# Side work of the preparation stage spread over twenty steps, and an in-place ReLU for two pairs at once between the sweeps

**Profile.** The page is one execution under the profiler, slowest core; times in us unless marked ns, Lnnn a source line. Parts: engine busy times, 40 slices in busy tenths (PEclk is TensorE's granted clock), DMA queues, the critical chain, the costliest instruction groups (busy, mean ns, idle before and its releaser), DMA issues. The chain is left out here.

```text
span 3933.8 us, 63262 instructions
## 1 busy us (share of the span) xinstructions
PE 3067.9 (78%) x14734; PEld 2072.3 (53%) x14734; DVE 1876.9 (48%) x5907; ACT 776.5 (20%) x2151; POOL 2807.4 (71%) x2819
## 2 busy tenths in 40 slices
PE   6788888888788887448777777777777777777778
PEld 5555656555565555225555555555555555554457
DVE  7444444444444444564444444444444444444443
ACT  4321221212212121251111111111111111111110
POOL 2677777777777777337777777777777777777771
PEclk9988989899998898657888888878887778788889
DMA  5433333333333333443333333333333333333335
GB/s 173 130 102 102 103 103 102 102 103 102 103 103 102 103 102 103 151 143 108 107 106 107 107 105 107 106 106 107 106 108 106 107 107 107 106 107 106 107 106 161
DMA packets 234571, 435.77 MB, mean 111 GB/s; under 512 B 89399, under 2 KB 140667, under 8 KB 234406
## 3 DMA queue, kind: packets, MB, share of 16 engines
q0 software_dynamic: 132672, 362.46, 31.3%
q1 hardware_dynamic: 95226, 66.48, 5.8%
q10 hardware_dynamic: 6636, 6.40, 0.5%
HBM read 402.49 MB, written 32.64 MB: 111 GB/s over the span
## 5 line engine op out<-in xcount | busy, mean ns | idle before, releaser
L1159 POOL DMA_INDIRECT rows<-h_tab,idx x1612 | 1609.4, 998 | 497.0 <-issue 438.1
L1190 PE MATMUL bank<-rows,work 128*128 128x256 f32 x3232 | 1081.9, 494 | 459.8 <-DMA rows<-h_tab,idx 457.2
L758 POOL DMA_INDIRECT rows<-g_tab,idx x1152 | 1129.3, 980 | 359.5 <-issue 349.1
L1190 PEld LDWEIGHTS bank<-rows,work 128*128 128x128 f32 x3232 | 763.2, 248 | 665.9 <-issue 535.4
L1255 DVE TENSOR_TENSOR scratch<-scratch,fc 128x256 f32<-128x256 f32 x406 | 173.7, 428 | 901.5 <-ACT scratch L1216 900.7
L779 PE MATMUL bank<-big,work 128*120 128x256 f32 x2254 | 533.8, 387 | 0.3
L779 PEld LDWEIGHTS bank<-big,work 128*120 128x120 f32 x2254 | 397.5, 183 | 67.0
L1226 ACT ACTIVATE work<-bank 128x64 f32<-128x64 f32 x404 | 90.5, 224 | 1612.9 <-PE bank L1190 1612.9
L769 PE MATMUL bank<-big 128*128 128x294 f32 x920 | 337.7, 494 | 59.2 <-DVE big L961 58.2
L1170 PE MATMUL bank<-scratch 40*128 40x256 f32 x812 | 321.9, 480 | 7.8 <-PEq L1462 7.3
L1247 DVE TENSOR_TENSOR work<-work,scratch 128x512 f32<-128x512 f32 x405 | 280.8, 693 | 72.7 <-DVE work L1241 72.7
(11 more groups left out here) (184 smaller groups left out, 2480.8 us busy)
## 6 DMA issues: line engine op xcount, KB each, us to landing
rows<-h_tab,idx POOLq DMA_INDIRECT x1612, 2.8
rows<-g_tab,idx POOLq DMA_INDIRECT x1152
scratch<-in_emb_rows SPq DMA_DIRECT2D x101, 80.0 KB
xh_tab<-rows SPq DMA_DIRECT2D x25, 256.0 KB, 2.2
g_tab<-big SPq DMA_DIRECT2D x25, 256.0 KB, 2.4
big<-xh_tab SPq DMA_DIRECT2D x5, 1280.0 KB, 14.2
x_tab<-rows SPq DMA_DIRECT2D x25, 256.0 KB, 2.1
h_tab<-rows SPq DMA_DIRECT2D x25, 256.0 KB, 2.2
```

Source lines behind the costliest of these rows:

```text
L758: pool.indirect_dma_start(out=m.rows[:, a, j, :], out_offset=None, in_=m.g_tab, in_offset=bass.IndirectOffsetOnAxis(ap=m.idx[:, q, J * a + ...
L1159: pool.indirect_dma_start(out=m.rows[:, a, j, :], out_offset=None, in_=m.h2_tab, in_offset=bass.IndirectOffsetOnAxis(ap=m.idx[:, q, J * a ...
L1190: last = nc.tensor.matmul(sums[b], m.sel[:, b, j, :, :].rearrange("p c n -> p (c n)"), m.rows[:, a, j, :], start=(j == 0), stop=(j == J - 1))
```

**Starting point.**

| what | before |
|---|---|
| median of 3 runs | 3931.99 us (3930.17 to 3934.01) |
| the profiled execution's own time | 3935.59 us |
| its span in the profile | 3933.8 us |
| busy: PE / DVE / ACT / POOL | 78% / 48% / 20% / 71% |
| preparation, first statistics of the first and of the last pair | 3.55 us and 113.91 us |
| between the sweeps, first ReLU and first work of sweep two | 1690.32 us and 1757.17 us |
| busy from 60 to 70 us: PE / DVE / ACT | 7.23 / 8.79 / 4.47 us |
| busy from 1730 to 1740 us: PE / DVE / ACT | 4.56 / 7.57 / 9.26 us |

**Task.**

```python
h = jnp.maximum(_layernorm(x, axis=-1), 0.0)
# inside the first layer:
agg = segment_sum(edge_weight[:, None] * h[src], dst)
y = relu(batchnorm((agg + eps * h) @ w1.T))       # sweep one
y = batchnorm((y @ w2.T) * deg_isqrt[:, None])    # second product
x = x + (relu(y) + h)                             # between the sweeps
h = jnp.maximum(_layernorm(x, axis=-1), 0.0)      # between the sweeps
# second layer: gather h[src], multiply, sum by dst  # sweep two
```

**Modification.** In `prepare` the side work keeps its instructions and its order, but its portions are placed at pair steps 1 to 10 and then at every second step, 12 to 20; the TensorE products that serve it move with it. DVE's 25 pair steps are all written out, where the last nine were in a loop of four with one behind it. In `between` the ReLU is written back into `agg3`, for two pairs at every even step (512 columns to an instruction, where it was 256 to each pair), in place of a double buffer; PE waits for it once in two pairs, and POOL clears that part of `agg3` only when the residual sums have been made.

```diff
+SPAN_STEP = 2 * DST_TILES + 2          # DST_TILES is 4
 ...
                 for k in range(DST_TILES):
-                    if at(i, k + 1):
+                    if at(i, 2 * k + 1):
...
-                    if at(i, k + 2):
+                    if at(i, 2 * k + 2):
...
-                    if at(i, k + 3):
+                    if at(i, 2 * k + 3):
...
-                if at(i, DST_TILES + 3):      # and + 4, + 5, + 6, + 7, + 8
+                if at(i, SPAN_STEP):          # and + 2, + 4, + 6, + 8, + 10
...
-            node_pairs(dve, step, peeled=16, unroll=4)
+            for i in range(PAIRS):
+                step(i, i % 4, i // 4, i < 2)
...
-                if at(i, DST_TILES + 6):      # PE
+                if at(i, SPAN_STEP + 6):
...
-                if at(i, DST_TILES + 3):      # PE
+                if at(i, SPAN_STEP + 1):
```

```diff
             def step(i, u, s, first):         # between, ACT
-                if not first:
-                    act.wait_ge(turned, i - 1)
-                    act.sem_inc(mark_a, 1)
-                for k in range(2):
-                    last = nc.scalar.activation(relu[:, u % 2, k, :], m.agg3[:, k, bass.ds(i * (2 * P), 2 * P)], ACT.Relu,
-                                                bias=m.shift[:, k:k + 1], scale=m.scale[:, k:k + 1])
-                last.then_inc(relu_ready, 1)
+                if u % 2 == 0:
+                    columns = bass.ds(i * (2 * P), 2 * P if at(i, PAIRS - 1) else 4 * P)
+                    for k in range(2):
+                        last = nc.scalar.activation(m.agg3[:, k, columns], m.agg3[:, k, columns], ACT.Relu,
+                                                    bias=m.shift[:, k:k + 1], scale=m.scale[:, k:k + 1])
+                    last.then_inc(relu_ready, 1)
                 if not (first or at(i, 2)):
                     norm(i - 3, (u - 3) % 4, None if at(i, 3, 4, 5, 6) else s - (u < 3))
                 if not first:
                     root(nc, m, act, var_ready, std_ready, i - 2, (u - 2) % 4)
...
             def step(i, b, s, first):         # between, PE
-                pe.wait_ge(relu_ready, i + 1)
+                if b == 0:
+                    pe.wait_ge(relu_ready, s + 1)
...
-                                                   relu[:, b, k, P * a:P * (a + 1)], m.ident[:, :])
+                                                   m.agg3[:, k, bass.ds(i * (2 * P) + P * a, P)], m.ident[:, :])
...
-            node_pairs(pe, step)
+            for i in range(PAIRS):
+                step(i, i % 2, i // 2, i < 2)
...
             for k in range(5):                # between, POOL
-                pool.wait_ge(relu_ready, (k + 1) * PAIRS // 5)
+                pool.wait_ge(x2_ready, (k + 1) * PAIRS // 5)
                 nc.gpsimd.memset(m.acc[:, 0:2, k * NPAD // 5:(k + 1) * NPAD // 5], 0.0)
-                pool.wait_ge(x2_ready, (k + 1) * PAIRS // 5)
```

More of the change, by code:

```diff
@@ L415, in aside @@
                     link(nc.vector.tensor_reduce(m.stacked[:, :].rearrange("p (s n) -> p s n", s=2), quarters, AX.X, ALU.add))
-                if at(i, DST_TILES + 4):
+                if at(i, SPAN_STEP + 2):
                     dve.wait_ge(small_in, 16 * 2)
@@ L431, in aside @@
                     link(nc.vector.tensor_copy(m.code[:, 0:ALL_CHUNKS], m.high_i))
-                if at(i, DST_TILES + 5):
+                if at(i, SPAN_STEP + 4):
                     dve.wait_ge(spread, 1)
@@ L465, in aside @@
                     windows(nc, m, link)
-                if at(i, DST_TILES + 7):
+                if at(i, SPAN_STEP + 8):
                     nc.vector.memset(m.base8_f[:, 0:CHUNKS], 0.0)
@@ L480, in aside @@
                     link(last)
-                if at(i, DST_TILES + 8):
+                if at(i, SPAN_STEP + 10):
                     link(nc.vector.tensor_scalar(m.thresh, m.thresh, m.spanmax[:, 0:1], None, ALU.is_le))
@@ L576, in step @@
                     transpose_g(i - 2, b, at(i, 2, 3))
-                if at(i, DST_TILES + 6):
+                if at(i, SPAN_STEP + 6):
                     pe.wait_ge(col_ready, 2)
@@ L1467, in between @@
         block = ctx.enter_context(nc.Block())
-        x2, h2, relu = m.tile_b, m.tile_a, m.y
+        x2, h2 = m.tile_b, m.tile_a
         early = (0, 1, 2, 3)
```

**Effect.** The kernel now needs 1.8% more time.

The changed kernel took 4005.44 us (median of 4 runs, 4000.21 to 4008.09) and the kernel before, run beside it, 3933.0 us: ratio 1.0177, 95% interval 1.0164 to 1.019. It is 72 us slower, far outside the range of the prediction.

What follows compares the result with a forecast made beforehand. DVE's side work and later waits were taken to bound the preparation, ACT the stage between the sweeps. About 5 us gained and 5 us lost gave 3932 - 5 + 5 = 3932 us, 3922 to 3942 in 8 of 10 cases.

Steps and rivals of the forecast that it cites:

- the range of the prediction: Whole kernel: 3922 to 3942 us in 8 of 10 cases, around a predicted 3932 us.
- Sum: 3932 - 5 + 5: Whole kernel: about 5 us gained in preparation and 5 us lost between the sweeps cancel, leaving 3932 us.
- Preparation, 5 us gained: Preparation: side work moved to where DVE idles makes 94.0 us of 99.0, about 5 us gained on the path.
- a bare step: Preparation: a pair step without side work, put at 2.47 us, the time of one right behind steps 2 to 12.
- the rival of stalls in written-out code: Preparation: DVE's stalls take half the gain; with a 1.8 us wide ReLU 6 to 9 us more; slower 0.2.
- Between the sweeps, 5 us lost: Between the sweeps: ACT sets the pace and idles over 1 us per two pairs; twelve turns lose about 5 us.
- The wide ReLU: Between the sweeps: one instruction for two pairs, estimated at 1.5 us against 2 x 1.08, saves fixed cost.
- the turn of two pairs: Between the sweeps, on ACT: 2.60 + 1.19 + 1.5 = 5.3 us, 0.4 more than before.
- GpSimd's later clearing: End of the stage between the sweeps: POOL's later clearing should stay under the last stores; no time given.

Runs made afterwards that it cites:

- run 23: No follow-up run: part of "345 instructions run 23 times", which says how often VectorE's loop in the first sweep runs; it has no measured time of its own.

**Why the prediction was wrong.**

**Main cause, missed altogether.** The prediction summed the two stages that the diff edits and took for granted that all other stages stay as they are ("Sum: 3932 - 5 + 5"). That step failed. Writing out VectorE's 25 preparation steps lengthened its program by 33 instructions ahead of the first sweep, and its loop there, 345 instructions run 23 times, came to lie where it is fetched again in each turn. Five packets of 8 KB a turn go over the instruction queue, where there were none, VectorE stands still for 3.3 us at the loop's branch instead of 0.65 us, TensorE waits for it (2.93 us instead of 0.26 us), and a turn takes 64.9 us instead of 61.7. That the loop's place is the cause was shown both ways: the kernel before with 33 memsets that nobody reads, and nothing of the change, took 4009.29 us beside 3936.32 us; the whole change with 95 more such memsets, which put the loop 128 instructions behind its old place, took 3939.71 us. The part of the change in the preparation alone, which has the written-out steps, took 4003.78 us. That the packets hold the loop's instructions is read from their times, which move with the loop; the trace does not record what they hold.

The Trainium skill, page "Runtime: NRT & Kernel Launch", section "Instruction fetch mechanics", says that prefetch is sequential and that a taken branch whose target lies outside the window held at that time forces a fetch before execution goes on. By that rule a loop pays at its branch once it no longer fits; the trace agrees, with 3.3 us there and five packets a turn. The same section gives refills of 16 KiB, 256 instructions; here VectorE's packets were 8 KB and came about 128 instructions apart, and putting the loop 190 instructions further back, where blocks of 256 with two held at a time, placed so that they fit the results at 0, 33 and 128 instructions, would have kept it, cost 42 us. Here the measurement decides.

**Preparation, 5 us gained: the mechanism held, the size is uncertain.** The forecast was that the side work would fill VectorE's idle time in the later steps. From pair 2 to pair 24 it foretold 94.0 us against 99.0; the trace of the changed kernel has 111.65 - 14.87 = 96.8 us. Two terms were mis-sized. The steps that carry side work were put at a bare step of 2.47 us each and 37.8 us of side work together, 72.4 us for fourteen; they took 74.3 us. The eight without side work were put at 21.7 us and took 22.5 us: five took 2.47 us, two 2.83 us and the last one 4.46 us. Traces scatter here too: VectorE's first instruction of sweep one stood at 124.96 to 128.23 us in five traces with the old preparation (the middle one 127.79 us) and at 122.99, 123.06 and 123.53 us in three with the new one. So the gain is between 1.4 and 5.2 us.

**Preparation, the rival of stalls in written-out code.** It was named as a way to lose half of the 5 us in the preparation itself. The written-out code was indeed what cost the time, but by moving a loop of the first sweep, and it cost some 70 us. That it named written-out code was luck in this: the forecast gave it no way to reach the first sweep.

**Between the sweeps, 5 us lost: right in mechanism, a little too large.** The wide ReLU was put at 1.5 us and took 1.50 us; from its end to the normalisation that waits for it 2.60 us were put and 2.52 us passed; the turn of two pairs was put at 5.3 us and took 5.20 us, against 4.87; ScalarE's idle time of over 1 us in two pairs is there, 1.34 us. The stage grew by 3.4 us. With this part alone the kernel took 3937.92 us against 3936.32 us, ratio 1.0003 with an interval from 0.9993 to 1.0012, so in the total it can't be told from nothing.

**GpSimd's later clearing** did not end the stage, as forecast: its last memset ran from 1827.26 us for 2.23 us, and sweep two began at 1831.4 us.

**The sum.** What the two edited stages do comes to about nothing, as forecast: with the first sweep's loop put back into a good place, the change measured 1.0005 times the time before, interval 0.9995 to 1.0014, which is 2 us less to 5.5 us more. The range was built from those two stages alone, and nothing in it stood for a shift of code.

**What to carry to other kernels.**

Whoever unrolls or adds code on an engine also moves every loop behind it. Not each of them pays for it: VectorE's loop of sweep two, 267 instructions, moved by the same 33, and sweep two took 2172.6 us against 2176.6. Count, for each engine, how many instructions stand ahead of its long loops before and after an edit, and look at the packets of the instruction queues first: a jump there (22 to 132 here), together with an idle time of kind "issue" right behind a loop's branch, points to a refetched loop. Judge such an edit only after the loop has been put back into a good place, with a few harmless instructions where the engine waits anyway; 95 memsets took 2.08 us here, inside a wait of VectorE.

A wide instruction that serves two steps saves fixed cost, but in an engine that works in order it takes away what filled the wait for the answer: 0.66 us were saved in each two pairs, and some 1 us more of idle time came in.

**What the runs showed of the hardware.**

- A loop of 345 instructions on VectorE ran without any instruction packet at two places 128 instructions apart, and with five packets of 8 KB a turn at 14, 33 and 190 instructions from the first. The mid-turn packets start some 120 to 135 executed instructions apart (75, 198 and 330 with 33; 50, 171 and 303 with 190; 91 and 217 with 14).
- A loop of 267 instructions on VectorE, in sweep two, was moved by the same numbers of instructions and ran at all five places without any such packet until its last turn; sweep two took 2172.6 to 2177.2 us.
- VectorE's idle time at the branch (median of 22) was 3.3 us with 33 instructions, 3.4 us with 190, and 4.5 us with 14, where two packets start within half a microsecond of each other right behind the branch; it was 0.65 us without packets.
- A turn of 61.65 us became longer by 2.5 us with 14 instructions, by 3.0 us with 33 and by 1.75 us with 190. That 190 cost the least is not explained in full: about 1 us a turn came back in a shorter wait of TensorE for gathered rows (1.3 us for 2.3 us), with 14 instructions as well, and why is open.
